# Attention blocks of two slots issued together on TensorE in a fused transformer layer

**Profiler page.** How to read it: one execution, slowest core, us unless ns; L and a number is a source line. 1 busy time by engine, 2 the same in 40 slices (tenths; PEclk the granted TensorE clock), 3 DMA queues, 4 the chain that set the end, 5 groups by cost and what they waited for, 6 DMA issues and landing times.

```text
span 468.7 us, 16951 instructions
## 1 busy us (share of the span) xinstructions
PE 440.4 (94%) x6305; PEld 408.2 (87%) x6305; DVE 372.2 (79%) x1667; ACT 329.6 (70%) x742; POOL 286.5 (61%) x434
## 2 busy tenths in 40 slices
PE   4889899989999999999999999999999999999986
PEld 3889798979898998989898998989899898988885
DVE  3658778796887979697887979788797969887975
ACT  4747777866767787776769677676877777675653
POOL 4746574774758577576757657575856757673520
PEclk9999999999999999999999999999999999999998
DMA  7755223242514324252423325251332425132001
GB/s 227 206 160 170 55 77 101 81 121 70 153 49 120 82 76 125 71 152 67 129 55 104 101 67 152 72 153 48 105 98 69 133 70 154 49 102 80 24 1 48
DMA packets 49363, 46.62 MB, mean 99 GB/s; under 512 B 4872, under 2 KB 48908, under 8 KB 49276
## 3 DMA queue, kind: packets, MB, share of 16 engines
q1 hardware_dynamic: 49280, 45.52, 34.3%
HBM read 8.54 MB, written 4.19 MB: 27 GB/s over the span
## 4 chain that ended last, share of the span: by engine, by line
PE 62%; DVE 18%; issue 7%; ACT 6%; SPq 3%; DMA 2%; POOL 1%; ACTq 0%; DVEq 0%; POOLq 0%
PE ps_d L437 39%; PE ps_s L572 5%; PE ps_t L588 5%; DVE raw_i L1053 4%; PE ps_t L592 4%; DVE tanh_g L1068 3%; DVE y L1087 2%; DVE stats L997 2%; DVE h_f L1072 2%; PE ps_y L611 2%; DMA q_aug<-q_parts 1%; PE ps_y L612 1%; ACT raw_i L876 1%; PE ps_y L613 1%; SPq L380 1%
## 5 line engine op out<-in xcount | busy, mean ns | idle before, releaser
L437 PE MATMUL ps_d<-xT_hi,w_hi 128*128 128x256 f32 x512 | 141.8, 299 | 4.3 <-DVE h_f L1072 3.3
L1053 DVE CUSTOM_DVE_ANT_0 raw_i<-ps_s,mask_rows 128x128 bf16<-128x128 f32 x512 | 117.1, 283 | 23.5 <-PE ps_s L572 23.5
L437 PE MATMUL ps_d<-xT_lo,w_hi 128*128 128x256 f32 x512 | 132.3, 282 | 0.0
L876 ACT ACTIVATE raw_i<-ps_t 128x512 f32<-128x512 f32 x128 | 76.9, 601 | 60.3 <-PE ps_t L592 60.1
L437 PEld LDWEIGHTS ps_d<-xT_hi,w_hi 128*128 128x128 f32 x512 | 97.4, 190 | 8.4 <-DVE h_f L1072 6.7
L437 PEld LDWEIGHTS ps_d<-xT_lo,w_hi 128*128 128x128 f32 x512 | 97.6, 191 | 0.0
L882 ACT ACTIVATE p_hi<-raw_i 128x512 bf16<-128x512 f32 x128 | 80.8, 631 | 5.0 <-PE ps_y L613 1.1
L1224 POOL TENSOR_TENSOR h_lo<-h_f,h_hi 128x256 fp32r<-128x256 f32 x96 | 75.9, 796 | 8.4 <-ACT h_hi L893 8.2
L1062 DVE TENSOR_TENSOR p_lo<-raw_i,p_hi 128x512 bf16<-128x512 f32 x97 | 72.0, 742 | 6.7 <-ACT p_hi L882 6.5
L588 PE MATMUL ps_t<-max_rows,mask_sel 112*128 112x128 bf16 x512 | 74.7, 222 | 0.1
L592 PE MATMUL ps_t<-q_aug,k_aug 97*128 97x64 bf16 x1024 | 74.1, 192 | 0.0
(11 more groups left out here) (141 smaller groups left out, 1136.1 us busy)
## 6 DMA issues: line engine op xcount, KB each, us to landing
k_aug<-k_parts SPq DMA_DIRECT2D x96, 160.0 KB, 2.8
q_aug<-q_parts SPq DMA_DIRECT2D x96, 128.0 KB, 2.5
x_in<-in_L_attn_x SPq DMA_DIRECT2D x16, 256.0 KB, 2.7
out_rows_dram<-out_rows SPq DMA_DIRECT2D x15, 256.0 KB, 2.2
v_win<-v_win SPq DMA_DIRECT2D x16, 136.0 KB, 2.6
v_win<-v_win SPq DMA_DIRECT2D x32, 68.0 KB, 2.2
raw_i<-in_L_ffn_w_gate SPq DMA_DIRECT2D x1, 768.0 KB, 7.8
raw_i<-in_L_ffn_w_up SPq DMA_DIRECT2D x1, 768.0 KB, 9.9
```

What stands on the lines that cost most here:

```text
L437: mm = pe.matmul(dst, a, m, start=first and n == 0, stop=last and n == len(pairs) - 1, skip_group_check=True)
L876: act.activation(p_f[:, u % 2], ps_t[u % 2][:], ACT.Exp).then_inc(s_exp, 1)
L1053: ins = dve.tensor_tensor_reduce(masked[:, u % 2, i], ps_s[u % 2][:, i * P:(i + 1) * P], mask_rows[:], -1.0, -2.0 * NEG, ALU.add, ALU.min, ...
```

**Old kernel.**

| | before |
|---|---|
| time, median of 3 runs | 471.78 us (471.31 to 474.62) |
| time of the profiled execution | 470.52 us |
| its span | 468.7 us |
| TensorE matmul (PE) busy | 440.4 us, 94% |
| VectorE (DVE) busy | 372.2 us, 79% |
| ScalarE (ACT) busy | 329.6 us, 70% |
| GpSimd (POOL) busy | 286.5 us, 61% |
| chain that ended last, by engine | PE 62%, DVE 18%, issue 7%, ACT 6%, POOL 1% |

**Reference program.**

```python
xn = layernorm(x)                          # x: 4096 tokens x 256, float32
qkv = xn @ Wqkv.T + bqkv                   # 16 heads of 16
scores = q @ k.T / sqrt(16)                # causal, window of 64 keys
y = softmax(where(mask, scores, -inf)) @ v
attn = y @ Wo.T + bo
h = silu(xn @ wg.T) * (xn @ wu.T)          # 768 hidden, wg/wu/wd = int32 weights / 127
out = x + attn + h @ wd.T
```

**Patch.** On TensorE, `attend` issues at each even `k` the scores by query of two slots, the scores by key of two slots, and PV of the two slots before; the fillers of both slots follow. The scores by query now run 4 slots ahead (`slot_ahead`), not 5, and the one block of them ahead of the main loop, with its maxima, is gone. `slot_ahead` is shared, so VectorE's `maxima` of a block also stands one slot later in VectorE's order; the rest of the order on VectorE, ScalarE and GpSimd is as it was.

```diff
--- before.py
+++ after.py
@@ -316,7 +316,7 @@
         def slot_ahead(c, b, k):
 
 
-            n = k + NQ + 1
+            n = k + NQ
             tile = TPC * c + n // NQ
             j = n // NQ
             if tile >= TPC * NC:
@@ -713,49 +713,54 @@
                                    skip_group_check=True)
                 mm.then_inc(s_restps, 1)
 
-            def step(c, b, exact):
-                for k in range(TPC * NQ):
-                    j, u = k // NQ, k % NQ
-                    t = TPC * c + j
-                    ahead = slot_ahead(c, b, k)
-                    if u == 0:
-                        pe.wait_ge(s_mrow, t + 1)
+            def attend(c, b, k):
+
+                t, u = TPC * c + k // NQ, k % NQ
+                if u == 0:
+                    pe.wait_ge(s_mrow, t + 1)
+                for kk in (k, k + 1):
+                    ahead = slot_ahead(c, b, kk)
                     if ahead is not None:
-                        if k == NQ - 1:
+                        if kk == NQ:
                             pe.wait_ge(s_qaug, QA * (c + 2))
                             pe.wait_ge(s_kaug, KA * (c + 2))
                             if is_first(c - 1):
                                 pe.wait_ge(s_open, 16)
                         scores_by_query(*ahead)
-                    if not (is_last(c) and k > 5):
-                        scores_by_key(t, j, b, u)
-                    if is_last(c) and k in (5, 6):
-                        scores_by_key(t, j, b, u + 1)
+                for kk in (k, k + 1):
+                    if not (is_last(c) and kk == 6):
+                        scores_by_key(t, k // NQ, b, kk % NQ)
+                if k == 2:
+                    pe.wait_ge(s_vwin, VA * (c + 1))
+                if is_first(c):
+                    if k == 2:
+                        pe.wait_ge(s_rest, 1)
+                    elif k == 4:
+                        pe.wait_ge(s_wlo, EARLY + 2)
+                    elif k == 6:
+                        pe.wait_ge(s_rest, 2)
+                for before in (k - 2, k - 1):
+                    if before >= 0:
+                        weighted_v(TPC * c + before // NQ, before // NQ, b, before % NQ)
+                    elif not is_first(c):
+                        weighted_v(t - 1, 1, 1 - b, NQ + before)
+
+            def step(c, b, exact):
+                for k in range(TPC * NQ):
+                    if k % 2 == 0:
+                        attend(c, b, k)
                     if is_first(c) and k == 6:
                         add_rests()
+                    if is_last(c) and k == 5:
+                        scores_by_key(TPC * c + 1, 1, b, 2)
                     fillers(c, b, k, exact)
-
-                    if k == 1:
-                        pe.wait_ge(s_vwin, VA * (c + 1))
-                    if is_first(c) and k == 1:
-                        pe.wait_ge(s_rest, 1)
-                    if is_first(c) and k == 3:
-                        pe.wait_ge(s_wlo, EARLY + 2)
                     if is_first(c) and k == 4:
                         pe.wait_ge(s_y, 1)
                         low_products(WD, WO)
-                    if is_first(c) and k == 5:
-                        pe.wait_ge(s_rest, 2)
-                    if is_first(c) and k == 7:
-                        pe.wait_ge(s_rest, 3)
-                    if k > 0:
-                        before = k - 1
-                        weighted_v(TPC * c + before // NQ, before // NQ, b, before % NQ)
-                    elif not is_first(c):
-                        weighted_v(t - 1, 1, 1 - b, NQ - 1)
 
             def all_steps(exact):
                 sweep(lambda c, b: step(c, b, exact))
+                weighted_v(2 * NC - 1, 1, 1, NQ - 2)
                 weighted_v(2 * NC - 1, 1, 1, NQ - 1)
                 last_output(0)
                 last_transpose_y(1)
@@ -799,7 +804,6 @@
             pe.wait_ge(s_qkf, 8)
             gate_up(0, 0, 0, False)
             gate_up(0, 0, 1, False)
-            scores_by_query(1, 1, 0, 0)
             pe.wait_ge(s_const, 16 * NCONST)
             transpose_max(0)
             pe.wait_ge(s_hf, 1)
@@ -1172,7 +1176,6 @@
                 maxima(0, 0, u)
             weights_from_int(2)
             hidden(0, 0)
-            maxima(1, 1, 0)
             hidden(0, 1)
             hidden(0, 2)
             step(0, 0)
```

**Estimate beforehand.** The prediction took TensorE, busy in 94% of the span, to set the end. Terms of +3.6, +2 and +1.3 us, together 6.9, less slack gave 6.2 us for 15 chunks: 471.8 + 93 = 565 us, range 520 to 598.

**Outcome.** Change in run time: +29.3%.

The changed kernel takes 610.23 us, median of 5 runs (605.41 to 612.79), against 471.78 us (470.56 to 474.62): 1.293 times the time before, 95% interval 1.287 to 1.298. That is 138 us more, and slower than any time in the stated range. The profiled execution took 605.41 us.

A forecast was written before the change was run, and what follows sets the result against it.

The forecast's parts named there:

- The direction: Whole kernel: forecast slower, with a chance of 94%; 3% within 1% and 3% faster by over 1%.
- the main cause: VectorE takes the fourth block of maxima of a tile one slot later, delaying the chain to the next scores.
- the sum per chunk: All terms together: 6.9 us, less some slack, so 6.2 us more for each of 15 chunks, 93 us.
- The saving of under 1 us a chunk: TensorE's attention/dense switches: four fewer each way per chunk at an estimated 0.1 us, under 1 us saved.
- Slots 6 and 7, whose end is set by the maxima: Chunk's end: maxima end 6.3 us after the pair begins, next pair starts at 8.5 instead of 4.9 us, +3.6.
- +2 us in slots 2 and 3 from the same chain: Slots 2 and 3: the same maxima chain with 2 us of output product to hide behind, estimated +2 us.
- +1.3 us for PV of slot 7: PV of slot 7, now before slot 0's dense work, needs GpSimd's remainder, held up by the maxima: +1.3 us.
- Slots 4 and 5: Slots 4 and 5 of each chunk: the forecast names no added time for them.
- less some slack that VectorE gains while TensorE stalls: VectorE, per chunk: slack gained during TensorE's stalls, taken off 6.9 us to leave 6.2 us.
- Two terms put at nothing: Slots 4 and 5 and TensorE's clock: the forecast gives no cost for either.
- The other side, 460 us with maxima in time: Maxima arrive in time and only the switches count: 471.8 - 15 x 0.8 = 460 us; 3% faster by over 1%.

**Why the prediction was wrong.**

The direction was right, and so was the main cause. But 610 us lies outside the range of 520 to 598 us, because the sum per chunk was too small: 6.2 us forecast against about 9.

Main cause of the measured outcome (a slot is four heads of a tile of 128 tokens, a chunk has two tiles and so 8 slots, and PV is the product of the exponentials with V): the change shortens the lead of the scores by query from 5 slots to 4, so VectorE takes the fourth block of maxima of each tile behind work that itself waits for TensorE's dense products. TensorE then stands idle before the transpose of the maxima, 68.7 us in 32 waits (3.26 us at the end of a chunk), where it had not waited before. With the shorter lead alone, in the old order of one slot at a time, the kernel took 549.7 us, 75 us over the kernel before. With the scores issued in pairs on top of that it took 580.6 us, 32 us more, and with PV in pairs too it is the changed kernel, another 30 us: together the 138 us. The other test agrees: with only this block of maxima put ahead of the waiting work on VectorE the changed kernel took 543.0 us instead of 610.2, 68 us less.

These shares hold for this order of steps. With the pairs as in the change but the lead of 5 kept, the kernel took 563.3 us, so the pairs alone cost 90 us and the shorter lead 48 us on top.

Point by point:

- The saving of under 1 us a chunk at TensorE's switches between attention and dense work: it is there, but lost in the waits. At full clock the scores and PV of two slots take 2.13 us as a pair (242.69 to 244.82) and took 2.44 us one by one (0.83 + 0.40 + 0.83 + 0.38 in slots 6 and 7 before), so about 0.3 us a pair, an estimated 1.2 us a chunk.
- Slots 6 and 7, whose end is set by the maxima, were to take 8.5 us instead of 4.9: measured 8.16 instead of 4.94, +3.2 against +3.6. The maxima were to end 6.3 us after the pair begins; they end at 6.28. The chain moved by hand row by row was right to 0.4 us. Part of the rest is that GpSimd's four operations were read as 1.3 us, up to a transpose that stood behind dense products and did not wait for them; they take 1.11 us, before and after.
- +2 us in slots 2 and 3 from the same chain: measured 9.50 instead of 7.07, +2.4. The transpose's wait is 1.15 us of it. Two waits were not forecast: 0.82 us of PV of slot 1 in the pair for its low part, which VectorE makes behind the work of the slot before, and 0.51 us of the output product for the low part of the transposed attention result.
- +1.3 us for PV of slot 7 waiting for the exponentials' low part from GpSimd: slots 0 and 1 grew by 1.67 us, but not by this wait. GpSimd ends at 253.77 us and PV of slot 7 starts behind that of slot 6, at 253.92, without one. The scores and PV of this pair ran at half clock, 3.42 us instead of 2.13, and took up the same time; with the maxima early and the scores at full clock the wait did appear, 1.24 us long. Another 0.78 us is the gate and up product waiting for VectorE to empty the V projection's bank, as no attention block stands between them any more. That the size came out near is luck.
- Slots 4 and 5 were taken as unchanged: +0.74 us, with waits of 0.41 us (PV of slot 3) and 0.24 us (ScalarE's copy).
- The step that failed: "less some slack that VectorE gains while TensorE stalls". 0.7 us a chunk was taken off with no row behind it. VectorE did come free (62% busy instead of 79%), but not to run ahead: its waits for the hidden blocks' activation, which hangs on TensorE's product, grew from 14.9 us in 20 to 100.6 us in 49.
- Two terms put at nothing failed with it: slots 4 and 5 (0.74 us) and the clock. The clock had been at 1.00 in the chunks (0.997 over the span), so no row of the kernel before showed what a long wait does to it; afterwards it was 0.92 on average, with stretches at 0.50 behind the wait. The growth by slots told above is of a chunk of the shortest kind (34.86 us), which already has 3.4 us at 0.50; those lie where PV would otherwise have waited for GpSimd, so they cost little. Chunks with the same work took 34.87, 36.13, 36.68 and 35.61 us at mean clocks of 0.95, 0.91, 0.89 and 0.92. With a mean of 35.8 us the longer stretches at half clock come to an estimated 1 us a chunk, 14 us in all. A kernel with spare products in the gap (602.6 us, clock 0.962) was 8 to 9 us faster, as the clock fell again behind another wait, so the clock's share was not separated by a run.
- Sum by rows: 3.2 + 2.4 + 1.7 + 0.7 is 8.06 us a chunk before rounding, and with 0.97 for the longer stretches at half clock 9.0, times 15 chunks 135 us; measured 138. Against the forecast of 6.2 the missing 2.8 us are the slack (0.7), slots 4 and 5 (0.7), the longer stretches (1.0), and 0.4 each in slots 0 and 1 and in slots 2 and 3, less the 0.4 that slots 6 and 7 came out below.
- The other side, 460 us with maxima in time: even with early maxima the paired kernel took 543.0 us. What the forecast held to be nearly free, the pairs, costs 32 us for scores and 30 us for PV on top of the shorter lead.

The Trainium skill, "Perfetto Trace Analysis", Optimization Strategies, says of a matmul engine that waits for others: "optimize those engines that are blocking the critical path to keep the matmul engine going." Here the trace agrees: moving one block of maxima a tile on VectorE gave back 68 us, filling TensorE's gap with spare products 8 to 9 us.

**What to carry to other kernels.**

When a reordering changes how many steps one engine runs ahead, follow each shared index to every engine that uses it: a lead shortened by one slot for two blocks issued together put a third engine's work behind two products of the same pair. For each result that the critical engine waits for, move its rows by hand to the new place and read the time to the next start; that was good to 0.4 us here. Then do the same for the short waits between blocks that now stand back to back, and take nothing off the sum for slack that no row shows.

**What the runs showed of the hardware.**

TensorE's granted clock fell to 0.50 for 3.4 to about 7 us (322.5 to 329.4 us) in or behind idle times of 3.26 us, and in the kernel with only the shorter lead behind a wait of 2.27 us, while the chunks of the kernel before stay at 1.00 with idle times of 0.23 and 0.24 us. In the kernel with spare products in the gap it fell behind one of 1.04 us that followed 0.43 and 0.37 us. In the kernel with pairs and the lead of 5 it fell after 205.5 us, behind two of 0.71 and 0.58 us (203.52 and 204.37); no wait that repeats from chunk to chunk was longer than 1.4 us there, and the mean clock was 0.905. So short waits close together came before a fall as well as one long wait; what in them brings it, no run shows. At 0.50 the dense products of 256 columns start 0.21 us apart (289.80 and 290.01) instead of 0.118. A busy share read from the page then overstates the work: TensorE's busy time grew by 30 us with the same 6305 products, and two kernels with the same products and about the same idle time (86.8 and 89.8 us) differed by 24.7 us in busy time, at clocks of 0.905 and 0.968.
